# Second attention: three of 52 pairs of maximum blocks per unit leave VectorE for ScalarE's ring and GpSimd

## The diff under test

Three of the 52 pairs of maximum blocks of a unit (numbers 20, 33 and 46) are no longer reduced by VectorE from their own banks. Their products, now 512 columns wide, go into two items of the ring ahead of score tiles 12, 23 and 34 of the unit before; ScalarE copies each to SBUF, and GpSimd folds the 512 columns in four steps to 32 (a maximum made of subtract, clamp and add), from which VectorE takes the last maximum at the end of the unit. A unit has 49 slots instead of 52 for its 51 tiles, so that two slots hold two tiles, and the half weighing is tied to each tile.

```diff
--- before.py
+++ after.py
@@ -1358,7 +1358,9 @@
     UNITS = HP * QH
     PIECES = 13
     PN = -(-NK // PIECES)
-    JOBS = QT * PIECES
+    AWAY, AWAY_BEFORE, LEFT = (20, 33, 46), (12, 23, 34), 32
+    DVE_JOBS = [job for job in range(QT * PIECES) if job not in AWAY]
+    JOBS = len(DVE_JOBS)
     SLOTS = JOBS
     TURN_AT, SCORES_AT = 4, 7
     QB_BEFORE = SLOTS + TURN_AT - SCORES_AT
@@ -1368,7 +1370,7 @@
     SB, PB, ACC = 3, 7, 7
     M_BANK = SB
     HALF = BANK // 2
-    assert KT < SLOTS and QB_BEFORE <= KT - 1 and 2 * (BATCHES - 1) + LAG >= SLOTS and LAG % 2 == 0
+    assert QB_BEFORE <= KT - 1 and LAG % 2 == 0 and max(AWAY_BEFORE) < QB_BEFORE - TURN_AT
 
     with ExitStack() as ctx:
         def sb(name, shape, dt=F32):
@@ -1387,6 +1389,9 @@
         o = sb("x_o", [P, QT, 2, 2, 32])
         osum = sb("x_osum", [P, QT, 2, HD + 1])
         rtotal = sb("x_rtotal", [P, QT, 2])
+        away = g["prefetched"].chunk[:, :, :, :].rearrange("p h n d -> p h (n d)")
+        above = sb("x_above", [P, 2, BANK // 2])
+        most = g["prefetched"].bias[:, :, 0:len(AWAY) * LEFT].rearrange("p h (i n) -> p h i n", n=LEFT)
         ps, big = g["ps"], g["big"]
         kT, vn, qn, on = g["kT"], g["vn"], g["qn"], g["on"]
         ident, identb = g["ident"], g["identb"]
@@ -1394,7 +1399,8 @@
         acc_zeroed, bo_added = sem("x_acc_zeroed"), sem("x_bo_added")
         ring_ready, ring_done = sem("x_ring_ready"), sem("x_ring_done")
         first_turned, first_kept = sem("x_first_turned"), sem("x_first_kept")
-        piece_ready, piece_maxed = sem("x_piece"), sem("x_maxed")
+        piece_ready, piece_maxed, away_folded = sem("x_piece"), sem("x_maxed"), sem("x_away_folded")
+        away_maxed = sem("x_away_maxed")
         max_ready, max_split = sem("x_max_ready"), sem("x_max_split")
         pv_done, oT_kept, o_summed, o_done = sem("x_pv"), sem("x_oT_kept"), sem("x_o_summed"), sem("x_o_done")
         dve_step, pool_step = sem("x_dve_step"), sem("x_pool_step")
@@ -1415,6 +1421,7 @@
 
 
 
+
         def has_output(u):
             return u > 0
 
@@ -1424,18 +1431,26 @@
         def has_qb(u):
             return u + 1 < UNITS
 
+        def has_away(u):
+            return u + 1 < UNITS
+
         def ring_start(u):
-            return 1 + sum(2 * KT + has_output(v) + has_qa(v) + has_qb(v) for v in range(u))
+            return 1 + sum(2 * KT + has_output(v) + has_qa(v) + has_qb(v) + 2 * has_away(v) * len(AWAY)
+                           for v in range(u))
 
         def score_at(u, kt, h):
             return (ring_start(u) + 2 * kt + h + (has_output(u) and kt >= O_BEFORE)
-                    + (has_qa(u) and kt >= QA_BEFORE) + (has_qb(u) and kt >= QB_BEFORE))
+                    + (has_qa(u) and kt >= QA_BEFORE) + (has_qb(u) and kt >= QB_BEFORE)
+                    + 2 * has_away(u) * sum(kt >= b for b in AWAY_BEFORE))
 
         def output_at(u):
             return score_at(u + 1, O_BEFORE, 0) - 1 if u + 1 < UNITS else ring_start(UNITS)
 
         def qa_at(u):
             return score_at(u - 2, QA_BEFORE, 0) - 1
+
+        def away_at(u, i, h):
+            return score_at(u - 1, AWAY_BEFORE[i], 0) - 2 + h
 
         def qb_at(u):
             return score_at(u - 1, QB_BEFORE, 0) - 1 if u > 0 else 0
@@ -1479,10 +1494,27 @@
                 nc.gpsimd.tensor_tensor(osum[:, :, :, :], o[:, :, 0, :, 0:HD + 1], o[:, :, 1, :, 0:HD + 1], ALU.add
                                         ).then_inc(o_summed, 1)
 
+            def fold_away(u, i):
+
+                pool.wait_ge(ring_done, away_at(u, i, 1) + 1)
+                wait(pool, max_ready, u)
+                n = BANK // 2
+                while n >= LEFT:
+                    link(nc.gpsimd.tensor_tensor(above[:, :, 0:n], away[:, :, n:2 * n], away[:, :, 0:n], ALU.subtract))
+                    link(nc.gpsimd.tensor_scalar(above[:, :, 0:n], above[:, :, 0:n], -LOWEST, 0.0, ALU.min, ALU.max))
+                    if n > LEFT:
+                        link(nc.gpsimd.tensor_tensor(away[:, :, 0:n], away[:, :, 0:n], above[:, :, 0:n], ALU.add))
+                    n //= 2
+                nc.gpsimd.tensor_tensor(most[:, :, i, :], away[:, :, 0:LEFT], above[:, :, 0:LEFT], ALU.add
+                                        ).then_inc(away_folded, 1)
+
             for u in range(UNITS):
                 split_maxima(u)
                 if u >= 2:
                     sum_output(u - 2)
+                if u + 1 < UNITS:
+                    for i in range(len(AWAY)):
+                        fold_away(u + 1, i)
             for u in range(UNITS - 2, UNITS):
                 sum_output(u)
             pool.wait_ge(g["last"].loaded, 16 * g["last"].LOADS)
@@ -1517,22 +1549,27 @@
                 pe.matmul(bank[0:rows, :], kT[half, pair_of(u), kt * P:kt * P + rows],
                           qb[half, u % 2, :], start=True, stop=True).then_inc(ring_ready, 1)
 
-            def product(u, job, h):
-
+            def product(bank, u, job, h, n):
                 t, j = job // PIECES, job % PIECES
                 half = slice(SLOT * h, SLOT * h + SLOT)
-                n = (u - 1) * JOBS + job
-                if h == 1:
-                    if job == 0 and u == 1:
-                        pe.wait_ge(first_kept, 1)
-                    if job == 0 and u > 1:
-                        pe.wait_ge(ring_done, qa_at(u) + 1)
-                    wait(pe, piece_maxed, n - 1)
-                k0 = min(j * PN, NK - PN)
-                mm = pe.matmul(ps[M_BANK + 2 * (n % 2) + h][:, 0:PN], qa[half, u % 2, t * P:(t + 1) * P],
-                               kT[half, pair_of(u), k0:k0 + PN], start=True, stop=True)
-                if h == 0:
-                    mm.then_inc(piece_ready, 1)
+                k0 = min(j * PN, NK - n)
+                return pe.matmul(bank[:, 0:n], qa[half, u % 2, t * P:(t + 1) * P],
+                                 kT[half, pair_of(u), k0:k0 + n], start=True, stop=True)
+
+            def products(u, at):
+
+                n = (u - 1) * JOBS + at
+                if at == 0 and u == 1:
+                    pe.wait_ge(first_kept, 1)
+                if at == 0 and u > 1:
+                    pe.wait_ge(ring_done, qa_at(u) + 1)
+                wait(pe, piece_maxed, n - 1)
+                product(ps[M_BANK + 2 * (n % 2) + 1], u, DVE_JOBS[at], 1, PN)
+                product(ps[M_BANK + 2 * (n % 2)], u, DVE_JOBS[at], 0, PN).then_inc(piece_ready, 1)
+
+            def away_products(u, i):
+                for h in range(2):
+                    product(free(away_at(u, i, h)), u, AWAY[i], h, BANK).then_inc(ring_ready, 1)
 
             def weigh(u, batch, first, n):
 
@@ -1564,30 +1601,38 @@
             pe.wait_ge(max_split, 1)
             turn_pair(0, free(qb_at(0)), ring_ready)
 
-            for slot in range(UNITS * SLOTS + SCORES_AT + LAG):
-                mu, job = slot // SLOTS + 1, slot % SLOTS
-                su, kt = (slot - SCORES_AT) // SLOTS, (slot - SCORES_AT) % SLOTS
-                scored = 0 <= su < UNITS and kt < KT
-                if scored and has_output(su) and kt == O_BEFORE:
-                    turn_output(su - 1)
-                if scored and has_qa(su) and kt == QA_BEFORE:
-                    turn_pair(su + 2, free(qa_at(su + 2)), ring_ready)
-                if scored and has_qb(su) and kt == QB_BEFORE:
-                    pe.wait_ge(max_split, su + 2)
-                    turn_pair(su + 1, free(qb_at(su + 1)), ring_ready)
-                if mu < UNITS:
-                    for h in (1, 0):
-                        product(mu, job, h)
-                if scored:
-                    for h in range(2):
-                        score(su, kt, h)
-                behind = slot - SCORES_AT - LAG
-                if behind >= 0:
-                    wu, step = behind // SLOTS, behind % SLOTS
-                    if step // 2 < BATCHES - 1:
-                        weigh(wu, step // 2, HALF * (step % 2), HALF)
-                    elif step % 2 == 0:
-                        weigh(wu, step // 2, 0, BANK)
+            def weigh_behind(tile):
+                if tile < 0:
+                    return
+                u, step = divmod(tile, KT)
+                if step < KT - 1:
+                    weigh(u, step // 2, HALF * (step % 2), HALF)
+                if step == KT - 2:
+                    weigh(u, BATCHES - 1, 0, BANK)
+
+            def scores(u, kt):
+                if has_output(u) and kt == O_BEFORE:
+                    turn_output(u - 1)
+                if has_qa(u) and kt == QA_BEFORE:
+                    turn_pair(u + 2, free(qa_at(u + 2)), ring_ready)
+                if has_away(u) and kt in AWAY_BEFORE:
+                    away_products(u + 1, AWAY_BEFORE.index(kt))
+                if has_qb(u) and kt == QB_BEFORE:
+                    pe.wait_ge(max_split, u + 2)
+                    turn_pair(u + 1, free(qb_at(u + 1)), ring_ready)
+                for h in range(2):
+                    score(u, kt, h)
```

(35 more changed lines are left out.)

## What the kernel has to compute

```python
def _L1_xattn_ref(q, k, v, Wq, bq, Wk, bk, Wv, bv, Wo, bo):
    B, Nq, C = q.shape                      # 1, 1024, 128
    Nkv = k.shape[1]                        # 6404
    H, D = (NUM_HEADS, HEAD_DIM)            # 16, 8
    qh = (q @ Wq.T + bq).reshape(B, Nq, H, D).transpose(0, 2, 1, 3)
    kh = (k @ Wk.T + bk).reshape(B, Nkv, H, D).transpose(0, 2, 1, 3)
    vh = (v @ Wv.T + bv).reshape(B, Nkv, H, D).transpose(0, 2, 1, 3)
    attn = jax.nn.softmax(jnp.einsum('bhqd,bhkd->bhqk', qh, kh) * D ** (-0.5), axis=-1)
    out = jnp.einsum('bhqk,bhkd->bhqd', attn, vh)
    return out.transpose(0, 2, 1, 3).reshape(B, Nq, C) @ Wo.T + bo
...
x = x + _L1_xattn_ref(_layernorm(x, axis=-1), ctx_1024, ctx_1024, ...)
```

## Where the time went without the edit

| | |
|---|---|
| median of three runs | 1555.5 us (1555.05 to 1556.83) |
| the profiled execution | 1555.71 us, span 1553.9 us |
| busy over the span | PE 1421.9 us (92%), DVE 1236.6 (80%), ACT 1074.0 (69%), POOL 80.9 (5%) |
| granted TensorE clock | 0.964 of full speed over the span, 1.00 in each stretch of the units from 625 to 1480 us |
| one unit, from maximum to maximum (L1665) | (1431.3 - 611.9) / 14 = 58.5 us |
| in 57 us of such units (757 to 814 us) | PE 56.55 us busy, DVE 56.18, ACT 55.26, POOL 1.16 |
| reduction of a pair, L1658, 128x2 from 128x986 | 780 times, mean 1176 ns |
| last reduction of a unit, L1665, 128x8 from 128x104 | 15 times, 261 ns |
| GpSimd tensor_tensor, L976, 128x512 f32 | 12 times, mean 1155 ns |

### Its profile

How to read it: one execution, slowest core, us unless ns; L and a number is a source line. 1 busy time by engine, 2 the same in 40 slices (tenths; PEclk the granted TensorE clock), 3 DMA queues, 4 the chain that set the end, 5 groups by cost and what they waited for, 6 DMA issues and landing times. The chain is left out here.

```text
span 1553.9 us, 31556 instructions
## 1 busy us (share of the span) xinstructions
PE 1421.9 (92%) x12549; PEld 611.4 (39%) x12549; DVE 1236.6 (80%) x1683; ACT 1074.0 (69%) x1888; POOL 80.9 (5%) x158
## 2 busy tenths in 40 slices
PE   7999999599756689999999999999999999999956
PEld 3667768344544422222222222322222222223224
DVE  5666565644657699999999999999999999998035
ACT  1312111222445459999999999999999999999931
POOL 0000000300122400000000000000000000000010
PEclk9999999699989979999999999999999999999976
DMA  7822400011000010000000000000000000000000
GB/s 243 281 85 89 165 0 1 27 35 47 26 22 24 0 21 1 2 2 1 1 2 1 1 1 2 1 1 1 1 2 1 2 1 2 2 2 1 2 1 14
DMA packets 31740, 43.51 MB, mean 28 GB/s; under 512 B 4469, under 2 KB 27834, under 8 KB 30714
## 3 DMA queue, kind: packets, MB, share of 16 engines
q1 hardware_dynamic: 31610, 41.69, 8.0%
HBM read 41.16 MB, written 0.52 MB: 27 GB/s over the span
## 5 line engine op out<-in xcount | busy, mean ns | idle before, releaser
L1616 ACT ACTIVATE x_probs<-banks 128x512 f32<-128x512 f32 (+1 forms) x1632 | 876.3, 630 | 30.1 <-PE banks L1517 24.6
L1658 DVE TENSOR_REDUCE x_cmax<-banks 128x2 f32<-128x986 f32 x780 | 859.4, 1176 | 11.4 <-PE banks L1532 9.9
L1550 PE MATMUL banks<-x_probs,v_nat 128*9 128x256 f32 x6464 | 511.4, 383 | 2.9 <-ACT x_probs L1616 0.9
L1517 PE MATMUL banks<-x_qb,kT 64*128 64x512 bf16 (+1 forms) x1632 | 323.9, 379 | 3.7 <-ACT x_probs L1616 3.7
L1532 PE MATMUL banks<-kT,x_qa 64*128 64x493 bf16 x1560 | 300.5, 382 | 6.0 <-DVE x_cmax L1658 5.3
L1532 PEld LDWEIGHTS banks<-kT,x_qa 64*128 64x128 bf16 x1560 | 75.1, 93 | 338.5 <-DVE x_cmax L1658 264.3
L1517 PEld LDWEIGHTS banks<-x_qb,kT 64*128 64x128 bf16 (+1 forms) x1632 | 144.1, 94 | 99.9 <-ACT x_probs L1616 45.2
L1550 PEld LDWEIGHTS banks<-x_probs,v_nat 128*9 128x9 f32 x6464 | 96.9, 88 | 206.5 <-issue 180.1
L496 ACT ACTIVATE a_pr<-a_ms,a_nmax 128x6404 f32<-128x6404 f32 x8 | 45.1, 5643 | 148.4 <-DVE a_nmax L393 148.4
L420 DVE COPY a_pT<-banks 128x512 f32<-128x512 f32 (+1 forms) x104 | 69.0, 670 | 57.7 <-PE banks L305 57.7
L326 PE MATMUL banks<-a_pT,a_ctx 128*128 128x128 f32 (+1 forms) x816 | 109.7, 278 | 4.7 <-DVE a_pT L420 4.7
(11 more groups left out here) (235 smaller groups left out, 924.9 us busy)
## 6 DMA issues: line engine op xcount, KB each, us to landing
a_ms<-in_fside_1xSxS_dram SPq DMA_DIRECT2D x6, 3202.0 KB, 10.4
a_ms<-in_fside_1xSxS_dram SPq DMA_DIRECT2D x10, 512.0 KB, 4.4
a_chunk<-in_ctx_dram SPq DMA_DIRECT2D x12, 256.0 KB, 3.6
p_chunk<-in_ctx_dram SPq DMA_DIRECT2D x12, 256.0 KB, 2.8
a_ms<-in_fside_1xSxS_dram SPq DMA_DIRECT2D x1, 1154.0 KB, 7.9
m_w<-in_L_ffn_w_gate_dram SPq DMA_DIRECT2D x16, 64.0 KB, 1.8
m_w<-in_L_ffn_w_up_dram SPq DMA_DIRECT2D x16, 64.0 KB, 1.9
m_w<-in_L_ffn_w_down_dram SPq DMA_DIRECT2D x16, 64.0 KB, 1.9
```

Of the source, the lines that this page charges most:

```text
L1517: pe.matmul(bank[0:rows, :], kT[half, pair_of(u), kt * P:kt * P + rows], qb[half, u % 2, :], start=True, stop=True).then_inc(ring_ready, 1)
L1550: mm = pe.matmul(ps[ACC][at:at + HD + 1, first:first + n], vn[0:rows, kt, 2 * pair_of(u) + h, :], probs[0:rows, (u * KT + kt) % PB, h, fir ...
L1616: nc.scalar.activation(probs[0:rows, tile % PB, h, :], bank_of(item)[0:rows, :], ACT.Exp).then_inc(ring_done, 1)
L1658: nc.vector.tensor_reduce(cmax[:, u % 2, job // PIECES, job % PIECES, :], big[:, M_BANK + 2 * (n % 2):M_BANK + 2 * (n % 2) + 2, 0:PN], AX_ ...
```

## Measured

Run time went up by 3.3%.

The changed kernel takes 1606.2 us (median of four runs, 1604.2 to 1608.8) against 1555.3 us for the kernel before beside it: 1.0327 times the time, 95% interval 1.0309 to 1.0344. It is slower by 51 us, where 18 us were forecast; the time lies above the range.

The account below looks back on a forecast made before the run. TensorE, as full as VectorE, was to bound a unit: 57.0 us own work, 2.1 new stalls, about 1 existing, 60.1, taken as 59.7; +1.2 us in 15 units, 18 us, gave 1573 us, range 1545 to 1590.

Parts of the forecast that it names:

- TensorE as full as VectorE: In second-attention slots, TensorE's steps total 1.10 us with no gap, beside VectorE's reductions 1.09 us apart.
- Direction: Whole kernel: slower, chance 0.68, by 1.2 us in each of 15 units, 18 us.
- The size of the stall: At the ring, each extra pair costs ScalarE 0.98 us, TensorE 0.22; stall some 0.7, three times per unit: 2.1.
- ScalarE's rate: Without products beside it, ScalarE takes 0.49 us per item; 112 items per unit are 55 us.
- Terms that were left out: The unit's sum had only TensorE's work 57.0, new stalls 2.1 and existing stalls about 1: 60.1, taken as 59.7 us.
- the absorption that did not happen: Part of the stalls may be absorbed, so a unit was taken as 59.7 us instead of 60.1.
- The waits that the ring had already: TensorE's existing stalls at the ring, put at about 1 us per unit.
- TensorE's own work: Half weighings, scores, products and turnings of a unit, put at 57.0 us before and after the change.
- The fold on GpSimd: About 8 us, fits between pairs; the third ends close to the unit's last reduction and could add a little.
- The way to the other side: Ring absorbs the extra pairs, TensorE has few stalls: 57.4 us per unit, about 1539 us; faster had chance 0.24.

## Looking back

### Why the kernel is slower, and where the prediction went wrong

The main cause: the change takes work from VectorE, which was not the only full engine, and puts it into the ring of three PSUM banks that TensorE fills and ScalarE empties in order, where the extra items stop TensorE. A slot is TensorE's round of a pair of maximum products, a tile's two scores and half a weighing of values by exponentials. A slot with an extra pair of blocks lasts 2.22 us where a plain one lasts 1.08. With the three pairs per unit taken out and the new layout of 49 slots kept, the kernel took 1550.7 us instead of 1606.2: the pairs cost 3.75 us in each of 15 units, 56 us.

That 56 is more than the 51 us of the change, because TensorE made the products of these pairs before too. From the distances between TensorE's starts in one steady unit of each kernel (58.6 and 61.8 us), the 3.2 us of the change are: 2.7 us of waits in the three slots with an extra pair (0.92 each), 0.4 in the two slots that now hold two tiles of scores, 0.3 around the three turnings (transposes of queries and outputs; 0.2 of it are longer waits), less 0.2 that came back from VectorE, which held up TensorE for 0.56 us per unit before and for 0.33 us after.

1. **TensorE as full as VectorE: right.** The prediction added up the distances between TensorE's starts and found a slot of 1.08 to 1.10 us beside VectorE's 1.09. With VectorE's reductions cut to half the columns in the kernel before (671 instead of 1176 ns) the time fell by only 0.57%, to 1547.5 us; the slot stayed at 1.08 us with VectorE idle 0.41 us of it. Relief of VectorE was worth 0.54 us per unit. A larger one was not tried, but with VectorE waiting for TensorE in every slot little more can be in it.

2. **Direction: right.** The ring of three banks was named as what stops TensorE, and the changed kernel shows TensorE waiting for the added copies in the slots with a pair, 2.22 us long each.

3. **The size of the stall: wrong, the main miss.** The prediction took ScalarE's time for two items less TensorE's for two products, 0.98 - 0.22, as some 0.7 us of stall, 2.1 us for three pairs, and then took 0.4 us off the unit in the hope that a part would be absorbed. The stall is 0.92 us, 2.75 for the three, and nothing of it is absorbed: the slots behind it last 1.08 us again, TensorE's own pace, at which it cannot catch up. The difference of two rates left out the order in the ring. The first score of the tile waits 0.25 us for the bank of the last exponential before it; the second waits 0.66 us more, until the first copy is done, and that copy stood behind the same exponential. With copies of 32 columns (195 instead of 597 ns) the slot fell by 0.40 us, the time of one copy: the first score waited 0.26 us as before, and the second 0.26 us for the short copy. (ScalarE's rate was read a little high as well: its starts lie 0.48 us apart in the last unit, not 0.49, which makes the difference of the rates 0.74.)

4. **Terms that were left out.** A unit was put at 59.7 us and came out at 61.8. Of the 2.1 us missing, 0.65 are the longer stalls and 0.4 the absorption that did not happen. Another 0.4 are the two slots with two tiles, in each of which TensorE waits 0.2 us (0.51 and 0.52 us from the scores to the weighing of the values, usually 0.31). That ScalarE needs 0.96 to 0.98 us for a tile's two exponentials, and TensorE 0.86 for a tile without products, accounts for about half of it; the rest was not taken apart. About 0.3 are the end of the unit, where three small reductions (209 ns each) and the last maximum stand between two pairs on VectorE and keep the banks of the products from TensorE for 0.33 us. In the kernel before, the last maximum alone did so for 0.22 us. VectorE's slack does not help there, as with two pairs of banks it can be only two pairs ahead or behind. The waits that the ring had already were put at about 1 us per unit and are 0.93 in the kernel before and 1.14 in the changed one: 0.64 in both at the seam of two units, where two tiles of scores follow each other with no weighing between them, and the rest behind the turnings. The last 0.2 is TensorE's own work, 57.2 us where 57.0 were put.

5. **The fold on GpSimd: right that it fits, wrong that it might add something.** Each takes 8.1 us, and the third ends 2.4 us before the unit's maximum. With the fold left out the kernel took 1607.0 us, the same.

6. **The way to the other side** needed a ring that absorbs the pairs. Putting the two items of a pair ahead of two different tiles, or TensorE's weighing ahead of the scores, brought the cost of a pair from 1.14 to 1.04 us, no further (1601.9 and 1602.6 us). ScalarE reads four items in a slot with a pair. Their starts lie 0.48 to 0.49 us apart, behind a first gap of 0.65, so it needs some 1.9 to 2.0 of the 2.22 us. Within that slot another order can win no more than the difference.

TensorE's stalls show an order that the Trainium skill, "PSUM — Partial Sum Buffer", section "Engine vs sequencer instructions", states: "MATMULs start and complete in program order". The trace agrees: the weighing at 962.89 us, which needs nothing of the ring's new items, starts only after the score that waited until 962.58 us. The Trainium skill, "ScalarE: Activation LUTs", section "What ACT_TABLE_LOAD costs", gives an activation with immediate scale and bias 186 ns + 0.833 ns per column, and an overlap of 93 ns between neighbours. An estimate by that page is 613 ns for a copy of 512 columns, 213 for one of 32, and 520 ns from one start of 512 columns to the next. The trace has 597 and 195 ns, so the slope agrees, and starts 480 to 490 ns apart. The measured distance is the one used here.

What stays open: whether a ring of four banks would hide the pairs. It was not tried; all eight banks are in use.

### What to carry to other kernels

Before moving work off the engine that looks full, add up the next engine's own work per period from the distances between its starts: when it is within 1%, the move wins at most that. Shrinking the suspected bottleneck's work artificially (here half the columns) measures the ceiling of every such change in one run. When work is put into a shared ring, price it by going through the ring item by item (which read frees the bank of which product, and when it ends); the difference of two throughputs gave 0.76 us here where the wait was 0.92. Slots and items that the new layout displaces belong in the sum too. And expect nothing to be absorbed if the engine that stalls has no slack.

### What the runs showed of the hardware

GpSimd busy with folds (operations from 128x512 down to 128x64) for 37% of a unit did not slow VectorE's reductions from PSUM (1177 ns with the folds, 1176 in the kernel before). A subtract on GpSimd of two strided halves, 128x512 in all, took 1.29 us, and the clamp of it 0.61. Of two copies by ScalarE in one slot, each made 402 ns shorter, TensorE's slot became shorter by 400 ns in all: only the first stood in its way.
